# Running the attention-weight stage three tiles behind the scores, where it was two

## The chip, the cores and the metric

The kernel runs on the 8 cores of one Trainium2 chip, each with its own share of the tokens and no exchange between cores. The time is that of the slowest core, in microseconds (us). Each core has TensorE (PE), VectorE (DVE), ScalarE (ACT), GpSimd (POOL) and SyncE (SP); SyncE only issues DMAs here.

## The reference

One layer: a local attention over a window of 17 neighbours, added to the input and normalized, then a mixture of 8 experts with the top two per token plus a shared expert, added and normalized again. The part that matters here is the attention:

```python
scores = jnp.stack([jnp.einsum('blhd,blhd->blh', q,
             k_pad[:, w:w + L].reshape(B, L, H, D)) for w in range(K)], axis=-1) * SCALE
soft_mask = jax.nn.sigmoid((width[..., None] - rel) * sharp[..., None])
attn = jax.nn.softmax(scores - (1.0 - soft_mask) * MASK_PENALTY, axis=-1)
out = sum((attn[..., w][..., None] * v_pad[:, w:w + L].reshape(B, L, H, D) for w in range(K)))
return silu(out @ Wout)
```

with 16384 tokens of width 1024, 16 heads of 64, K = 17. Each core has 2048 tokens.

## The kernel before

A core works through its tokens in two halves of 1024, one after the other, and each half runs all stages: projections q, k and v; the attention loop; the output projection; first normalization and router; five groups of experts; second normalization. A half has 8 tiles of 128 tokens (NT = 8).

All operations go through a small program recorder. It keeps, for each engine, the order in which operations were written down, and adds semaphore waits where a tile or a DRAM tensor is written and read. So the order of the Python code is the order on each engine's queue. Operations of one kind have one line in the profile, that of a helper: L336 matmuls, L342 transposes, L355 ScalarE copies, L351 ScalarE activations, L364 most of VectorE, L328 DMAs.

The attention loop (lines 688 to 749) has three parts for a tile i:
- the scores: knorm(i+2) and qnorm(i+1) on VectorE, transposes, then 32 small matmuls into ps_A and ps_B that give each query 144 keys; three ScalarE copies to swide; two score writes to DRAM (sc_dram, the profile's scdram<-swide; the second waits for the first);
- emit_A(i): a gather (ccg<-scdram) reads the 17 keys of the diagonal band; VectorE and ScalarE make the softmax; a scatter (awdram<-abfc) writes the 17 weights per head back into a band in DRAM;
- emit_B(i): a read-back (R<-awdram for even tiles, kpark<-awdram for odd ones, 576 KB) brings the band as a wide matrix; TensorE transposes it in two rounds, ScalarE copies it, TensorE multiplies it with v, ScalarE copies the result, TensorE transposes it and ScalarE copies it to qpark, where the output projection (lines 765 to 772) reads it.

In iteration i the scores of tile i come first, then emit_B of an earlier tile, then emit_A(i). All five DMAs of an iteration are on SyncE's queue, in the order score write, score write, read-back, gather, scatter. Read-backs use two buffers by parity of the tile. On ScalarE emit_B's copies stand ahead of the exp of emit_A(i). The weights of the output projection are loaded by GpSimd ahead of the loop.

Of the kernel before, what the change touches and what calls it, by code (L numbers as in the profile page):

```python
# [18 lines left out]
NT = 8  # L19
# [199 lines left out]
def build_program():  # L219
# [34 lines left out]
    with contextlib.ExitStack() as st:  # L254
# [72 lines left out]
        def dma(eng, dst, src, tag=""):  # L327
            P.op(eng, lambda e, d=dst, s=src: e.dma_start(out=d, in_=s),  # L328
                 rd=[src], wr=[dst], dma=True, tag=tag)
# [9 lines left out]
        def tr(dst, src, tag=""):  # L339
            b = src.base_partition()  # L340
            strips = (b // 32, (b + src.partition_size() + 31) // 32)
            P.op("tensor", lambda e, d=dst, s=src: e.transpose(d, s, ident[:]),  # L342
                 rd=[src, ident[:]], wr=[dst], tag=tag, strips=strips)
# [80 lines left out]
        for half in range(_HLIM):  # L424
          try:
# [160 lines left out]
            def emit_A(i):  # L586
                dma("sync", ccg[i % 2][:].rearrange("p (h w) -> p h w", h=NH),
                    bass.AP(sc_dram[i].tensor, 0,
                            [[2305, 128], [144, NH], [1, K17]]), tag=f"scg{hx}")
                lg = ccg[i % 2]  # L590
                vop("scalar_tensor_tensor", lg[:],
                    [zb[:, CPT * i:CPT * (i + 1)], -PEN, lg[:]],
                    (ALU.mult, ALU.add), tag=f"lg{hx}")
                lg3 = lg[:].rearrange("p (h w) -> p h w", h=NH)
                P.op("vector",
                     lambda e, o=sm8[:, 0:16], ii=lg3:
                         e.reduce_max(o, ii, axis=AX.X, negate=True),
                     rd=[lg3], wr=[sm8[:, 0:16]], tag=f"mxn{hx}")
                nmb = sm8[:, 0:16].unsqueeze(2).broadcast_to([128, NH, K17])
                vop("tensor_tensor", lg3, [lg3, nmb], (ALU.add,), tag=f"sub{hx}")  # L600
                act(lg[:], lg[:], AF.Exp, tag=f"exp{hx}")
                vop("reduce_sum", sm8[:, 16:32], [lg3], (AX.X,), tag=f"sum{hx}")
                vop("reciprocal", sm8[:, 32:48], [sm8[:, 16:32]], tag=f"rin{hx}")
                rib = sm8[:, 32:48].unsqueeze(2).broadcast_to([128, NH, K17])
                vop("tensor_tensor",
                    abfc[i % 2][:].rearrange("p (h w) -> p h w", h=NH),
                    [lg3, rib], (ALU.mult,), tag=f"anrm{hx}")
                dma("sync",
                    bass.AP(aw_dram[i].tensor, 0,
                            [[2305, 128], [144, NH], [1, K17]]),  # L610
                    abfc[i % 2][:].rearrange("p (h w) -> p h w", h=NH),
                    tag=f"asc{hx}")
# [3 lines left out]
            def emit_B(i):  # L616
                aw = awideP[i % 2]
                dma("sync", aw, aw_dram[i], tag=f"awrb{hx}")
                ao_tm = R1[:, 4096 + 1024 * (i % 2):4096 + 1024 * (i % 2) + 1024]
                for w in range(2):  # L620
                    for hh in range(8):
                        s = 8 * w + hh
                        tr(ps_t0[:, 128 * hh:128 * hh + 128],
                           aw[:, 144 * s:144 * s + 128], tag=f"aT{hx}")
                        tr(ps_t1[0:16, 128 * hh:128 * hh + 128],
                           aw[:, 144 * s + 128:144 * s + 144], tag=f"aTb{hx}")
                    scopy(ATa[w], ps_t0[:], tag=f"aTe{hx}")
                    scopy(ATb[w], ps_t1[0:16, :], tag=f"aTbe{hx}")
                    av = (ps_A[:, 0:512], ps_A[:, 512:1024])[w]
                    for hh in range(8):  # L630
                        s = 8 * w + hh
                        mm(av[:, 64 * hh:64 * hh + 64],
                           ATa[w][:, 128 * hh:128 * hh + 128],
                           R3[:, 1024 * i + 64 * s:1024 * i + 64 * s + 64],
                           True, False, tag=f"av{hx}")
                        mm(av[:, 64 * hh:64 * hh + 64],
                           ATb[w][0:16, 128 * hh:128 * hh + 128],
                           R3[0:16, 1024 * (i + 1) + 64 * s:
                              1024 * (i + 1) + 64 * s + 64],
                           False, True, tag=f"avb{hx}")  # L640
                    scopy(ao_tm[:, 512 * w:512 * w + 512], av, tag=f"aoev{hx}")
                for c in range(8):
                    tr(ps_t0[:, 128 * c:128 * c + 128],
                       ao_tm[:, 128 * c:128 * c + 128], tag=f"aoT{hx}")
                scopy(qpark[:, 1024 * i:1024 * (i + 1)], ps_t0[:],
                      tag=f"aofm{hx}")
# [44 lines left out]
            for i in range(NT):  # L691
                if i + 2 <= NT:
                    knorm(i + 2)
                if i + 1 < NT:
                    qnorm(i + 1)
                qt = bscr[i % 2]
                pst = (ps_t0, ps_t1)[i % 2]
                for c in range(8):
                    tr(pst[:, 128 * c:128 * c + 128], qt[:, 128 * c:128 * c + 128],
                       tag=f"qT{hx}")  # L700
                vop("tensor_scalar", qfm[i % 2][:], [pst[:], gq_c, qbS_c],
                    (ALU.mult, ALU.add), tag=f"qfme{hx}")

                if _S3 < 2:
                    continue
                for s in [x for x in range(NH) if x % 2 == 0] + \
                         [x for x in range(NH) if x % 2 == 1]:
                    if s < 9:
                        dst = ps_A[:, 512 * (s // 3) + 144 * (s % 3):
                                   512 * (s // 3) + 144 * (s % 3) + 144]  # L710
                    else:
                        j = s - 9
                        dst = ps_B[:, 512 * (j // 3) + 144 * (j % 3):
                                   512 * (j // 3) + 144 * (j % 3) + 144]
                    lhs = qfm[i % 2][64 * (s % 2):64 * (s % 2) + 64,
                                     128 * (s // 2):128 * (s // 2) + 128]
                    rhs = R2[64 * (s % 2):64 * (s % 2) + 64,
                             1152 * (s // 2) + 128 * i:1152 * (s // 2) + 128 * i + 144]
                    mm(dst, lhs, rhs, True, False, tag=f"sc{hx}")
                    rhsb = bmask[64 * (s % 2):64 * (s % 2) + 64,  # L720
                                 128 * i:128 * i + 144]
                    mm(dst, lhs, rhsb, False, True, tag=f"scb{hx}")
                if _S3 < 3:
                    continue
                fs_sw = swide[:].ap[0][0]
                srcA = bass.AP(ps_A[:].tensor, int(ps_A[:].offset),
                               [[1536, 128], [512, 3], [144, 3], [1, 144]])
                dstA = bass.AP(swide[:].tensor, 0, [[fs_sw, 128], [432, 3],
                                                    [144, 3], [1, 144]])
                scopy(dstA, srcA, tag=f"scevA{hx}")  # L730
                dma("sync", bass.AP(sc_dram[i].tensor, 0,
                                    [[2304, 128], [1, 1296]]),
                    swide[:, 0:1296], tag=f"scoutA{hx}")
                srcB1 = bass.AP(ps_B[:].tensor, int(ps_B[:].offset),
                                [[1536, 128], [512, 2], [144, 3], [1, 144]])
                dstB1 = bass.AP(swide[:].tensor, 1296, [[fs_sw, 128], [432, 2],
                                                        [144, 3], [1, 144]])
                scopy(dstB1, srcB1, tag=f"scevB{hx}")
                srcB2 = bass.AP(ps_B[:].tensor, int(ps_B[:].offset) + 1024,
                                [[1536, 128], [1, 144]])  # L740
                scopy(swide[:, 2160:2304], srcB2, tag=f"scevB2{hx}")
                dma("sync", bass.AP(sc_dram[i].tensor, 1296,
                                     [[2304, 128], [1, 1008]]),
                    swide[:, 1296:2304], tag=f"scoutB{hx}")
                if i >= 2:
                    emit_B(i - 2)
                emit_A(i)
            emit_B(NT - 2)
            emit_B(NT - 1)

# [362 lines left out]
```

How the kernel before makes its waits and increments, by code:

```python
            def _run(eng):  # L179
                for o in ops:
                    if o.eng != eng_name:
                        continue
                    need = {}
                    for d in o.deps:
                        p = ops[d]
                        pc = chan(p)
                        if not need_edge(p, o):
                            continue
                        m = p if p.inc else p.marker
                        assert m is not None, f"no marker for op {p.i} ({p.tag})"
                        v = m.cnt
                        if need.get(pc, 0) < v:
                            need[pc] = v
                    if o.dma and o.prev_target > 0:
                        if need.get(o.slot, 0) < o.prev_target:
                            need[o.slot] = o.prev_target
                    for pc in sorted(need):
                        v = need[pc]
                        if floors.get(pc, 0) >= v:
                            continue
                        eng.wait_ge(sems[pc], v)
                        floors[pc] = v
                    ins = o.emit(eng)
                    if o.inc:
                        ins.then_inc(sems[chan(o)], 16 if o.dma else 1)
                if eng_name == "sync":
                    for c in sorted(totals):
                        if c != "sync" and floors.get(c, 0) < totals[c]:
                            eng.wait_ge(sems[c], totals[c])
```

## Time and profile before

| what | us |
|---|---|
| median of 2 runs | 2297.19 (2294.84 to 2299.55) |
| the profiled execution | 2304.11 |
| its span on the slowest core (core 4) | 2302.5 |
| shortest span of a core (core 1) | 2280.0 |
| TensorE matmuls busy | 1539.5 (67%) |
| VectorE busy | 542.3 (24%) |
| ScalarE busy | 563.9 (24%) |
| mean granted clock of TensorE, core 4 | 0.774 |

A span is the time from the first to the last instruction of a core. Busy time is summed over instructions, so it can't be read as how well an engine is used; the granted clock is a share of 2.4 GHz. The attention loop takes from about 214 to 545 us in half 0 and from about 1355 to 1691 us in half 1.

### The profile page before, as it was taken

How to read it: one execution, taken by the hardware profiler on the slowest of the kernel's cores; microseconds unless marked ns; L12 is line 12 of the kernel's file. 1: busy time of each engine (PE TensorE's matmuls, PEld its weight loads, DVE VectorE, ACT ScalarE, POOL GpSimd, SP SyncE). 2: the span in 40 equal slices, each digit the busy share in tenths (PEclk: the TensorE clock that was granted, in tenths of full speed). 3: DMA queues.
4: the chain of work that ended last, by engine and by line, in shares of the span. 5: the costliest groups of instructions: out<-in, count | busy, mean ns of one | idle time of the engine just before them, and what ended most of it. 6: DMA issues, size and time to landing. Idle time of an engine off the chain costs nothing.

```text
span 2302.5 us, 22876 instructions; the slowest of 8 cores (2280.0 to 2302.5 us)
## 1 busy us (share of the span) xinstructions
PE 1539.5 (67%) x8492; PEld 787.4 (34%) x8492; DVE 542.3 (24%) x814; ACT 563.9 (24%) x836; POOL 117.5 (5%) x136
## 2 busy tenths in 40 slices
PE   0694254548477989989806932445475779889896
PEld 0342122324433434434303412223234334344342
DVE  0154212101311221212212443211013122212223
ACT  0353122214311202021204531222243202021122
POOL 0120000000200000000001200000002000000000
PEclk9996555557588999999957965555575989999998
DMA  9222212130272535430292222121203625534203
GB/s 229 45 37 48 70 35 69 35 56 1 35 113 37 74 47 82 72 58 1 37 218 43 37 57 61 36 68 35 57 1 53 94 37 74 83 64 74 37 1 110
DMA packets 142341, 139.37 MB, mean 61 GB/s; under 512 B 73239, under 2 KB 106136, under 8 KB 142234
## 3 DMA queue, kind: packets, MB, share of 16 engines
q0 software_dynamic: 60960, 84.55, 23.9%
q1 hardware_dynamic: 76890, 36.60, 6.4%
q10 hardware_dynamic: 4384, 16.78, 2.2%
q8 instruction: 70, 1.15, 0.2%
q14 instruction: 37, 0.30, 0.0%
HBM read 189.36 MB, written 33.10 MB: 97 GB/s over the span
## 4 chain that ended last, share of the span: by engine, by line
PE 62%; DMA 18%; DVE 7%; ACT 6%; issue 5%; another core or an unknown queue 2%; SPq 0%; DVEq 0%; ACTq 0%; POOL 0%; POOLq 0%
PE ps_A L336 38%; PE ps_B L336 14%; PE ps_t L342 9%; DMA scdram<-swide 3%; DVE bscr L364 3%; DMA wpool<-Su 3%; ACT R L355 2%; DMA qpark<-Wd 2%; DMA R<-awdram 2%; DMA wpool<-Wd 2%; DMA wpool<-Sd 1%; DMA wrf<-Wr 1%; DMA bscr<-x 1%; DVE xtm L364 1%
## 5 line engine op out<-in xcount | busy, mean ns | idle before, releaser
L336 PE MATMUL ps_A<-wpool,R 128*128 128x512 bf16 x2176 | 504.6, 386 | 31.5 <-DMA wpool<-Su 18.5
L355 ACT COPY R<-ps_t 128x512 bf16<-128x512 bf16 (+2 forms) x242 | 186.6, 785 | 784.2 <-PE ps_t L342 781.2
L342 PE MATMUL ps_t<-sb_ident,bscr 128*128 128x128 bf16 x1312 | 147.2, 264 | 339.7 <-DVE bscr L364 208.8
L336 PEld LDWEIGHTS ps_A<-wpool,R 128*128 128x128 bf16 x2176 | 210.8, 99 | 279.8 <-issue 52.0
L336 PE MATMUL ps_B<-wpool,R 128*128 128x512 bf16 (+1 forms) x1088 | 238.7, 367 | 42.7 <-DMA wpool<-Sd 26.8
L351 ACT ACTIVATE fscr<-ps_A 128x512 f32<-128x512 f32 x236 | 140.6, 598 | 442.1 <-PE ps_A L336 430.9
L342 PEld LDWEIGHTS ps_t<-sb_ident,bscr 128*128 128x128 bf16 x1312 | 112.9, 119 | 392.5 <-issue 360.1
L336 PE MATMUL ps_A<-qpark,R 128*128 128x512 bf16 x768 | 180.0, 381 | 2.9 <-DVE xtm L364 2.9
L336 PEld LDWEIGHTS ps_B<-wpool,R 128*128 128x128 bf16 x1088 | 101.1, 100 | 167.9 <-issue 58.5
L342 PE MATMUL ps_t<-sb_ident,R 128*128 128x128 bf16 (+1 forms) x384 | 74.5, 289 | 81.8 <-DMA R<-awdram 77.3
L336 PE MATMUL ps_A<-R 128*128 128x64 bf16 (+1 forms) x512 | 86.6, 228 | 57.9 <-ACT R L355 57.9
L336 PEld LDWEIGHTS ps_A<-qpark,R 128*128 128x128 bf16 x768 | 73.0, 98 | 83.1 <-issue 8.0
L342 PE MATMUL ps_t<-sb_ident,kpark 128*128 128x128 bf16 (+1 forms) x256 | 55.5, 281 | 58.1 <-DMA kpark<-awdram 55.6
L364 DVE SCALAR_TENSOR_TENSOR bscr<-ps_B,rwall,fscr 128x512 bf16<-128x512 f32 x64 | 48.0, 751 | 195.5 <-PE ps_A L336 172.8
L364 DVE SCALAR_TENSOR_TENSOR bscr<-ps_A,rwall,fscr 128x512 bf16<-128x512 f32 x64 | 48.0, 751 | 192.2 <-PE ps_A L336 192.2
L336 PEld LDWEIGHTS ps_A<-R 128*128 128x128 bf16 (+1 forms) x512 | 51.4, 100 | 94.9 <-issue 66.4
L336 PE MATMUL ps_B<-qpark,R 128*128 128x512 bf16 x256 | 68.6, 425 | 19.9 <-DMA qpark<-Wd 19.9
L364 DVE SCALAR_TENSOR_TENSOR xtm<-ps_B,xtm 128x512 f32<-128x512 f32 x64 | 41.2, 686 | 158.9 <-PE ps_B L336 156.4
L342 PEld LDWEIGHTS ps_t<-sb_ident,R 128*128 128x128 bf16 (+1 forms) x384 | 35.6, 106 | 117.4 <-issue 87.7
L364 DVE SCALAR_TENSOR_TENSOR ccg<-zb,ccg 128x272 f32<-128x272 f32 x16 | 7.1, 442 | 229.0 <-DMA ccg<-scdram 229.0
L364 POOL CAST bscr<-xtm 128x1024 bf16<-128x1024 f32 x16 | 18.3, 1153 | 832.8 <-DVE xtm L364 780.5
L336 PE MATMUL ps_B<-kpark,R 128*128 128x512 bf16 x256 | 60.5, 379 | 0.0
(133 smaller groups left out, 1295.3 us busy)
## 6 DMA issues: line engine op xcount, KB each, us to landing
scdram<-swide SPq DMA_DIRECT2D x16, 648.0 KB, 2.9
xtm<-x ACTq DMA_DIRECT2D x2, 4096.0 KB, 29.6
wpool<-Wkv POOLq DMA_DIRECT2D x4, 2048.0 KB, 32.6
qpark<-Wg POOLq DMA_DIRECT2D x8, 1024.0 KB, 29.8
kpark<-Wu POOLq DMA_DIRECT2D x8, 1024.0 KB, 35.4
wpool<-Wg POOLq DMA_DIRECT2D x8, 1024.0 KB, 16.2
wpool<-Wu POOLq DMA_DIRECT2D x8, 1024.0 KB, 21.5
qpark<-Wd POOLq DMA_DIRECT2D x8, 1024.0 KB, 11.2
```

Source lines behind the costliest of these rows:

```text
L336: e.matmul(d, l, r, start=s0, stop=s1),
L342: P.op("tensor", lambda e, d=dst, s=src: e.transpose(d, s, ident[:]), rd=[src, ident[:]], wr=[dst], tag=tag, strips=strips)
L351: e.activation(o, i, f, bias=b, scale=s, accum_out=a),
L355: P.op("scalar", lambda e, o=out, i=in_: e.copy(o, i), rd=[in_], wr=[out], tag=tag)
L364: return f(o, *ii, *aa)
```

## The change

In iteration i the loop runs emit_B(i - 3), from iteration 3 on, where it ran emit_B(i - 2), from iteration 2 on. Behind the loop stand three emit_B, of tiles 5, 6 and 7, where there were two.

```diff
-                if i >= 2:
-                    emit_B(i - 2)
+                if i >= 3:
+                    emit_B(i - 3)
                 emit_A(i)
+            emit_B(NT - 3)
             emit_B(NT - 2)
             emit_B(NT - 1)
```

## Rows read from the trace of the kernel before

**Rows 1.** The page's head: span of the slowest core.
```profile
span 2302.5 us, 22876 instructions; the slowest of 8 cores (2280.0 to 2302.5 us)
```

**Rows 2.** Timeline of SyncE's queue, half 0: start us, us, engine, line, DMA.
```profile
227.51 3.43 SPq L328 DMA_DIRECT2D scdram<-swide  x2
233.36 0.37 SPq L328 DMA_DIRECT2D ccg<-scdram  x1
240.86 0.37 SPq L328 DMA_DIRECT2D awdram<-abfc  x1
251.79 3.46 SPq L328 DMA_DIRECT2D scdram<-swide  x2
...
275.73 3.38 SPq L328 DMA_DIRECT2D scdram<-swide  x2
279.37 0.32 SPq L328 DMA_DIRECT2D R<-awdram  x1
282.27 0.37 SPq L328 DMA_DIRECT2D ccg<-scdram  x1
...
314.95 3.45 SPq L328 DMA_DIRECT2D scdram<-swide  x2
...
499.18 0.37 SPq L328 DMA_DIRECT2D awdram<-abfc  x1
499.74 0.76 SPq L328 DMA_DIRECT2D R<-awdram  x1
```

**Rows 3.** The same timeline in half 1, its first iterations.
```profile
1371.59 3.44 SPq L328 DMA_DIRECT2D scdram<-swide  x2
...
1398.61 3.43 SPq L328 DMA_DIRECT2D scdram<-swide  x2
...
1424.96 3.39 SPq L328 DMA_DIRECT2D scdram<-swide  x2
...
1430.99 0.37 SPq L328 DMA_DIRECT2D ccg<-scdram  x1
...
1464.41 3.71 SPq L328 DMA_DIRECT2D scdram<-swide  x2
```

**Rows 4.** Timeline, the softmax subtraction and exp, iterations 0 and 6.
```profile
237.95 0.44 DVE L364 TENSOR_TENSOR ccg<-ccg,sm 128x272 f32<-128x272 f32 x1
238.49 0.43 ACT L351 ACTIVATE ccg<-ccg 128x272 f32<-128x272 f32 x1 [10.10 <-DVE ccg L364]
...
445.20 0.44 DVE L364 TENSOR_TENSOR ccg<-ccg,sm 128x272 f32<-128x272 f32 x1
...
460.98 0.43 ACT L351 ACTIVATE ccg<-ccg 128x272 f32<-128x272 f32 x1
```

**Rows 5.** The chain that ended last, behind the loop: start us, us, what.
```profile
510.03 3.47 PE ps_t L342 x16
...
528.41 3.47 PE ps_t L342 x16
...
545.54 7.25 PE ps_A L336 x24
...
1655.38 3.47 PE ps_t L342 x16
...
1673.77 3.47 PE ps_t L342 x16
...
1690.90 6.31 PE ps_A L336 x24
```

**Rows 6.** Waits of SyncE's queue, 225 to 510 us: us, times, longest.
```profile
SPq L201 <- DMA awdram<-abfc: 6.5, 1, 6.5
```

**Rows 7.** Stretches: length, busy PE, PEld, DVE, ACT, POOL, clock, DMA; last: PE alone.
```profile
510.00:528.40 18.40, 13.40 (x72) 6.99 (x73) 0.00 (x0) 6.00 (x7) 0.00 (x0) 0.50 0.11 29
528.40:545.50 17.10, 13.36 (x73) 7.17 (x74) 0.00 (x0) 4.99 (x6) 0.00 (x0) 0.50 0.00 1
...
549.50:551.50 2.00, 2.00 (x10) 0.98 0.00 0
```

## The prediction

> **What bounds the kernel now.** The page comes first: it gives the span of the profiled core, to which every sum below is added [rows 1]. The change touches only the attention loop over eight token tiles, which runs once in each half of the kernel, so the rest is read from views of those two stretches. The timeline of SyncE's queue comes next, because the loop's score spill, gather, weight scatter and weight read-back are all issued there, in program order. Its score write of iteration i, the first row of each iteration, is the loop's metronome: the distance from one to the next is the period. In half 0 the periods are 251.79 - 227.51 = 24.28 us and 275.73 - 251.79 = 23.94 us where no emit_B is inside (iterations 0 and 1), and 314.95 - 275.73 = 39.22 us where emit_B(0) is inside (iteration 2) [rows 2]. So one emit_B inside the loop costs 39.22 - 23.94 = 15.28 us.
>
> Why it costs anything, although emit_A(i) waits on DMAs meanwhile, is seen on ScalarE. Without an emit_B the exp of emit_A starts 0.1 us after the subtraction it needs (237.95 + 0.44 to 238.49). With one, the subtraction of iteration 6 is done at 445.64 and the exp starts at 460.98, because ScalarE runs in order and emit_B's copies stand ahead of it; VectorE, and with it the next tile's norms, waits behind that exp [rows 4]. The loop is thus a latency chain: scores, copy, spill, read-back, emit_B's TensorE and ScalarE steps, exp, scatter, next scores. No engine is full.
>
> The read-back of iteration 2 (R<-awdram, for emit_B(0)) goes out at 279.37, that is 0.26 us after SyncE has finished issuing the score writes (275.73 + 3.38 = 279.11) [rows 2]. It waits for the score writes' turn in the queue, not for the weight scatter of its own tile, which left 38.5 us before (240.86 is that scatter). That is the point on which the change turns: one more iteration of distance between scatter and read-back has no stall to remove inside the loop.
>
> There is one place where scatter and read-back meet: the end of the loop. The scatter of tile 7 is issued at 499.18, the read-back of tile 6 directly behind it at 499.74, and TensorE starts emit_B(6) only at 510.03, 10.29 us after that issue [rows 2, 5]. The read-back of tile 7 is held on SyncE for 6.5 us by the scatter [rows 6]; emit_B(6) covers this.
>
> **What the change removes.** In each half iteration 2 loses its emit_B and becomes like iteration 1. In half 0 this takes 39.22 us down to 23.94 us: -15.28 us [rows 2]. In half 1 the period with emit_B(0) is 1464.41 - 1424.96 = 39.45 us, but the two periods without one are 27.02 and 26.35 us [rows 3]: there the second score write landed late, and in an iteration without emit_B nothing covers a late gather, while with it the 15.3 us of waiting exp does (460.98 - 445.64). I take the nearer row, 26.35, since it belongs to the same half and the iteration just ahead: 39.45 - 26.35 = -13.10 us. The other end is half 0's clean 23.94, for -15.51 us.
>
> **What it moves inside the loop.** Iterations 3 to 7 each run emit_B of a tile one lower. The instructions, their count and their place are the same: the read-back still stands behind score writes and ahead of the gather on SyncE, the copies still ahead of the exp on ScalarE. Cost nothing, by the same periods. The parity of the read-back buffer flips (R1 and kpark); the kpark one is first written an iteration later, after its readers, so no new wait.
>
> **What it adds at the end.** emit_A(7) ends as now, overlapped by emit_B(4) in the place of emit_B(5). Then three emit_B run instead of two. The first pays what emit_B(6) pays now: the 10.29 us from issue to TensorE stand in both versions. The added one costs the distance between two consecutive emit_B in the tail: 528.41 - 510.03 = 18.38 us in half 0, 1673.77 - 1655.38 = 18.39 us in half 1 [rows 5]. It is dearer than inside the loop by some 3 us because nothing of emit_A lies beside it: VectorE's busy time in that stretch is 0.00 [rows 7]. Behind it the output projection starts directly on TensorE, with its weights loaded long before; nothing there absorbs time, and all later stages move with it.
>
> A new crowding: the read-backs of tiles 5 and 6 both become free to issue behind the scatter, whereas now the second of the pair (tile 7) is held until the scatter has landed. The nearest case in the trace is a score write with a read-back right behind it. From the end of the score issues to the gather, which waits for them, it is 233.36 - 230.94 = 2.42 us without a read-back and 282.27 - 279.11 = 3.16 us with one, in half 1 1430.99 - 1428.35 = 2.64 us [rows 2, 3]. So +0.74 and +0.22; I take 0.6 in half 0, below its row as other iterations there show less, and 0.2 in half 1. The lower end is 0. The upper is a full share, priced among the rivals.
>
> The read-back of tile 7 must now wait for emit_B(5) to finish reading kpark. It goes out at most one emit_B after the first starts and has another whole emit_B, 18.4 us, to land [rows 5]; if that cover were gone it would cost up to the 10.3 us that a read-back takes behind a scatter.
>
> The Trainium skill (DMA: Bandwidth & Descriptors, "Queues, rings and completion order") says that the descriptors of one issuing engine's row are consumed in ring order on each DMA engine. By that rule the crowding would be nearly nothing and the sum 0.8 us smaller; the rows above show a small delay all the same, and the sum goes by them.
>
> **Sum.** Half 0: 18.38 - 15.28 + 0.6 = +3.7 us. Half 1: 18.39 - 13.10 + 0.2 = +5.5 us. Together +9.2 us. The profiled execution took 2304.11 us (span 2302.5, the rest around it), which gives 2313.3; it was 6.9 us above the median of the timed runs, 2297.19, so the forecast against the median is 2306.4 us, +0.4%.
>
> **Rivals.**
> (a) TensorE's clock rises inside the longer tail. For it: TensorE gets 0.50, its 1.2 GHz level, through the whole loop, and 0.98 some 4 us after the dense matmuls of the projection begin [rows 7]; three emit_B are 54 us of near-continuous work where there were 35. If the third ran at the 2.4 GHz level, its 13.4 us of busy time would halve, 6.7 us in each half: 9.2 - 13.4 = -4.2, 2293.0 us. This ends below the time before, and decides from the moment the third emit_B shows a clock above 0.5. Against it: both stretches of the present tail stay at 0.50, 35.5 us on end, with the same pauses for ScalarE's copies in each. Chance 0.06. The Trainium skill (TensorE: Matmul & The Clock Gate, Part 1) says that the clock is throttled by default and that activity releases it; the two rows at 0.50 show that emit_B's kind of activity has not done so here.
> (b) The first tail read-back escapes the scatter. If the 10.29 us were a data wait that one more tile of distance lifts, it would fall by the scatter's 6.5 us, to 3.8 [rows 6]: 9.2 - 13.0 = -3.8, 2293.4 us. Against it: tile 6's read-back does not need tile 7's scatter today either; it goes out 0.56 us behind it and is late in the queue. Tile 5's takes the same position. Chance 0.05.
> (c) The change does nothing: the same emit_B costs in the tail what it costs in the loop, 2297.2 us. It would need a tail step of 15.3, against 18.4 read twice. Chance 0.06.
> (d) The two crowded read-backs, 576 KB each, share the DMA engines evenly, and the first lands later by a whole transfer, 10.29 - 6.5 = 3.8 us, in each half: 9.2 - 0.8 + 7.6 = 16.0, 2313.2 us. For it: nothing holds the second back any more. Against it: the score write with a read-back behind it loses only 0.2 to 0.7. Chance 0.10.
>
> **How the numbers follow.** The forecast has 0.70, which leaves 0.03 for what I do not see. Its own bounds: a clean iteration 2 in half 1 takes 2.4 off and no crowding 0.8, for +6.0; a disturbed one in half 0 (26.35 for 23.94) adds 2.4 and 0.74 of crowding in both halves 0.7, for +12.3. Where the clock rises in the projection varies: its first 24 matmuls took 7.25 and 6.31 us in the two halves [rows 5], 0.9 each way. The two timed runs lie 2.4 from their median. That makes 2299 to 2312; reaching (d) makes 2299 to 2314, which holds 0.8. A change of 2% is about what a measurement of this kernel can tell from none, and is 46 us here: none of the cases comes near it on either side, so within 2% has 0.98 and each side 0.01.
>
> **What would show it.** Right: in both halves of the new profile the third period of score writes is 24 to 27 us and the fourth about 39.5; the first tail read-back takes 9 to 11 us from issue to TensorE; three tail steps of 18.4, 18.4 and 17.1 us at a clock of 0.50. The step for the removed emit_B is wrong if that period is outside 23.9 to 27; the crowding step if TensorE starts more than 1 us later behind the first tail read-back; (a) if any tail step is below 17 us. What would break the whole: a wait of TensorE on awdram between tail steps, or another stage whose length changes.

## Result and profile after

| | before | after |
|---|---|---|
| median of the timed runs | 2297.58 us | 2308.48 us |
| profiled execution | 2304.11 us | 2304.16 us |
| its slowest core, span | core 4, 2302.5 us | core 0, 2302.6 us |
| mean of the eight spans in it | 2290.6 us | 2292.9 us |

The ratio is 1.0045, with a 95% interval of 1.003 to 1.0061: the change costs 10 us, between 7 and 14. The medians take in disturbed executions of both kernels, which the ratio leaves out. The two profiled executions happen to have the same span, so the cost has to be looked for in the stretches that changed, not in the span. The first lines of the new page:

```profile
span 2302.6 us, 22763 instructions; the slowest of 8 cores (2282.9 to 2302.6 us)
```

The timeline of SyncE's queue in half 0, core 0 (start, length, engine, line, DMA), which answers to [rows 2]:

```profile
230.21 3.48 SPq L328 DMA_DIRECT2D scdram<-swide  x2
...
254.34 3.56 SPq L328 DMA_DIRECT2D scdram<-swide  x2
...
278.09 3.50 SPq L328 DMA_DIRECT2D scdram<-swide  x2
283.98 0.37 SPq L328 DMA_DIRECT2D ccg<-scdram  x1
...
301.78 4.27 SPq L328 DMA_DIRECT2D scdram<-swide  x2
306.20 0.33 SPq L328 DMA_DIRECT2D R<-awdram  x1
...
342.46 3.71 SPq L328 DMA_DIRECT2D scdram<-swide  x2
...
484.56 0.37 SPq L328 DMA_DIRECT2D awdram<-abfc  x1
485.09 0.81 SPq L328 DMA_DIRECT2D kpark<-awdram  x1
486.15 0.33 SPq L328 DMA_DIRECT2D R<-awdram  x1
507.22 0.32 SPq L328 DMA_DIRECT2D kpark<-awdram  x1
```

The third period, 301.78 - 278.09 = 23.69 us, has no read-back in it any more; it was 39.22 [rows 2]. The first read-back now stands in the fourth period, which is 40.68 us long. At the end the read-backs of tiles 5 and 6 go out one behind the other at 485.09 and 486.15, behind the scatter, and that of tile 7 only at 507.22: it waits for emit_B(5) to finish with kpark. In half 1, answering to [rows 3]:

```profile
1393.16 3.43 SPq L328 DMA_DIRECT2D scdram<-swide  x2
...
1419.42 3.38 SPq L328 DMA_DIRECT2D scdram<-swide  x2
...
1445.29 3.73 SPq L328 DMA_DIRECT2D scdram<-swide  x2
```

The third period is 25.87 us. The chain that ended last, at the end of both loops (start, length, what), answering to [rows 5]:

```profile
485.09 10.50 DMA kpark<-awdram
...
495.83 3.47 PE ps_t L342 x16
...
514.22 3.47 PE ps_t L342 x16
...
532.60 3.47 PE ps_t L342 x16
...
1629.66 7.66 DMA kpark<-awdram
...
1637.57 3.47 PE ps_t L342 x16
...
1655.95 3.47 PE ps_t L342 x16
...
1674.33 3.47 PE ps_t L342 x16
```

Three tail steps: 18.39, 18.38 and, up to the output projection, about 17.3 us in half 0, the same in half 1. Busy time by stretch over these three (length; PE, PEld, DVE, ACT, POOL; clock; DMA), answering to [rows 7]:

```profile
495.80:514.20 18.40, 13.40 (x72) 7.04 (x73) 0.00 (x0) 6.00 (x7) 0.00 (x0) 0.50 0.17 41
514.20:532.60 18.40, 13.40 (x73) 7.04 (x73) 0.00 (x0) 6.00 (x7) 0.00 (x0) 0.50 0.00 0
532.60:550.00 17.40, 13.45 (x73) 7.25 (x75) 0.00 (x0) 5.16 (x7) 0.00 (x0) 0.50 0.00 1
```

The clock stays at 0.50, the 1.2 GHz level, through all three. So inside the added work nothing is new; it is one more step of the kind that was there. Core 0 stands for the rest with some spread: over the eight cores the third period is 23.7 to 26.0 us in half 0 and 25.5 to 26.0 in half 1, and the fourth 39.4 to 41.5.

To compare kernels more finely than by one core, I use the loop length: from the first score write to the first matmul of the output projection, in the timelines of all 8 cores, averaged. All loop numbers in this table are worked out in that way.

| kernel | loop, half 0 | loop, half 1 | sum | ratio of times to before (95%) |
|---|---|---|---|---|
| before, first profile | 319.6 | 319.8 | 639.4 | 1 |
| before, two more profiles | 318.7, 317.4 | 319.3, 318.3 | 638.0, 635.7 | |
| three behind (the change) | 321.3 | 324.8 | 646.1 | 1.0045 (1.003 to 1.0061) |
| the same, more rounds | 322.5 | 324.8 | 647.3 | 1.006 (1.004 to 1.0081) |
| one behind | 315.0 | 314.3 | 629.3 | 0.9998 (0.9957 to 1.0038) |
| the same, more rounds | 315.7 | 315.8 | 631.5 | 0.9997 (0.998 to 1.0014) |
| four behind | 326.3 | 327.6 | 653.9 | 1.0098 (1.0067 to 1.013) |
| three, first tail read-back early | 312.7 | 315.0 | 627.7 | 0.9954 (0.9937 to 0.9971) |
| two, exp first | 287.3 | 289.0 | 576.3 | 0.9794 (0.9709 to 0.9879) |
| two, read-backs early | 275.5 | 266.7 | 542.2 | 0.958 (0.9528 to 0.9631) |
| three, read-backs early | 280.8 | 279.6 | 560.4 | 0.9656 (0.9609 to 0.9702) |
| two, lagged softmax | 214.9 | 213.9 | 428.8 | 0.9059 (0.9018 to 0.91) |
| three, lagged softmax | 222.0 | 219.3 | 441.3 | 0.9173 (0.9092 to 0.9253) |

Over its profiles the kernel before has a sum of 637.7 us and the changed one 646.7: +9.0 us.

### The profile page after: what moved, and what is told of

It is laid out like the page before. It is cut to its first block, busy times and chain, and to the rows that moved or that the text cites. A ratio compares the mean times of both kernels' runs of the same rounds, so it can differ in the third digit from the quotient of the medians.

```text
span 2302.6 us, 22763 instructions; the slowest of 8 cores (2282.9 to 2302.6 us)
## 1 busy us (share of the span) xinstructions
PE 1531.7 (67%) x8376; PEld 788.6 (34%) x8492; DVE 542.4 (24%) x814; ACT 564.1 (24%) x836; POOL 117.7 (5%) x136
## 3 DMA queue, kind: packets, MB, share of 16 engines
q8 instruction: 70, 1.15, 0.2%
## 4 chain that ended last, share of the span: by engine, by line
PE 61%; DMA 18%; DVE 7%; ACT 6%; issue 5%; another core or an unknown queue 2%; SPq 0%; DVEq 0%; ACTq 0%; POOL 0%; POOLq 0%
PE ps_A L336 37%; PE ps_B L336 14%; PE ps_t L342 9%; DMA scdram<-swide 3%; DVE bscr L364 3%; DMA wpool<-Su 3%; ACT R L355 2%; DMA wpool<-Wd 2%; DMA qpark<-Wd 2%; DMA kpark<-awdram 2%; DMA wrf<-Wr 1%; DMA bscr<-x 1%; DVE xtm L364 1%; DMA wpool<-Sd 1%
## 5 line engine op out<-in xcount | busy, mean ns | idle before, releaser
L336 PE MATMUL ps_A<-wpool,R 128*128 128x512 bf16 x2118 | 498.6, 386 | 36.8 <-DMA wpool<-Su 17.8
L336 PE MATMUL ps_B<-wpool,R 128*128 128x512 bf16 (+1 forms) x1072 | 242.5, 373 | 40.8 <-DMA wpool<-Sd 25.1
L336 PE MATMUL ps_A<-sb_validrow,sb_bkrow 1*128 1x512 f32 (+1 forms) x12 | 8.7, 825 | 79.3 <-DMA sb_validrow<-validrow 64.6
L364 POOL CAST bscr<-xtm 128x1024 bf16<-128x1024 f32 x16 | 18.4, 1155 | 839.0 <-DVE xtm L364 786.6
```

Of the source, the lines that this page charges most:

```text
L336: e.matmul(d, l, r, start=s0, stop=s1),
L364: return f(o, *ii, *aa)
```

## The experiments

**Is the cost one step of a ladder?** Two kernels change nothing but the distance. One behind:

```diff
-                if i >= 2:
-                    emit_B(i - 2)
+                if i >= 1:
+                    emit_B(i - 1)
                 emit_A(i)
-            emit_B(NT - 2)
             emit_B(NT - 1)
```

> emit_B(i - 1) in iteration i, one emit_B behind the loop. My theory: distance itself is worth nothing inside the loop, each emit_B that leaves the tail saves a tail step of 18.4 us and costs what it costs in the loop (15.4 us in half 0, 13 to 14.5 in half 1), so the kernel gains 3 us in half 0 and 4 to 5 in half 1. The only read-back left behind the loop must wait until the scatter of tile 7 has landed, about 7 us, and then 4.4 of its own, 11.5 against 10.3: 1 us back in each half. Sum -5 to -7 against the kernel before, about 2291.5 us. Rival (distance is slack): with one iteration between scatter and read-back the read-back waits for the scatter in every iteration, periods grow by some us, slower than the kernel before.

The ratio was 0.9998, with a sign that the interval leaves open, so this kernel and the changed one were run more often:

> One behind once more, since its first times left the sign open (0.9998, 0.9957 to 1.0038) while its loops had shortened by 10 us in the trace. By the loop lengths 8 to 10 us below the kernel before, a ratio of about 0.996; if the other stages give it back, 1.000.

> The changed kernel on the same chip in the same rounds. Its loops had grown by 6.8 us in the trace and its time by 10 us: a ratio of 1.003 if the loops are all, 1.0045 as first measured if something outside them adds 3 us.

The loops of one behind are 8.4 and 6.2 us shorter than the 637.7 of two behind, as expected, but the time is the same, 0.9997, between 4.6 us less and 3.2 us more. The expectation in times is missed. The periods rule the rival out: with one iteration of distance they average 39.4 to 41.4 us, those of two behind 39.3 to 40.8, so no read-back waits for the scatter in the loop. Where the scatter does bite is the end, where the read-back of tile 7 has nothing to hide behind. The chain of one behind, core 0, half 0:

```profile
516.04 8.04 DMA awdram<-abfc
...
524.24 3.35 DMA kpark<-awdram
...
527.83 3.47 PE ps_t L342 x16
```

The scatter lands after 8.0 us, and the read-back behind it needs 3.35 alone (from its issue to TensorE 3.6 us here, 3.5 to 6.5 over the cores). Averaged over cores and profiles, it is 11.3 us from the scatter's issue to TensorE in half 0 and 9.7 in half 1, as against 10.9 and 8.4 in the kernel before. This is the 1 us that was expected. Why the 6 to 8 us of shorter loops do not show in the time stays open: outside the loops the profiled executions take 1652.0 and 1649.4 us on average of the cores, 1651.2 in the first profile of before and 1646.7 in both of the change, so executions differ there by nearly as much as the effect. The changed kernel was again slower, 1.006. Its expectation had 1.003 if the loops were all and 1.0045 if something outside them adds to it; the interval takes in only the second, and what that something is stays open too.

Four behind:

```diff
-                if i >= 2:
-                    emit_B(i - 2)
+                if i >= 4:
+                    emit_B(i - 4)
                 emit_A(i)
+            emit_B(NT - 4)
+            emit_B(NT - 3)
             emit_B(NT - 2)
             emit_B(NT - 1)
```

> emit_B(i - 4) in iteration i, four emit_B behind the loop. My theory: one more step of the same kind as the change, +3 us in half 0 and +4 to +5 in half 1, so 7 to 9 above the changed kernel, about 2316 us; the fourth period falls to 24 to 26 us, the tail has four steps of 18.4, 18.4, 18.4, 17.1 at a clock of 0.50. Rival (the clock rises in a long tail): the fourth step is shorter than 17 us. Rival (the change cost something once, at the start or through the crowded read-backs): the same time as the changed kernel.

The time is 1.0098 of the kernel before, 12 us above the changed kernel where 7 to 9 were expected, though with a wide interval, and the loops have grown by 7.2 us over the mean of the two profiles of three behind: a second step like the first in the loops. The fourth period is 24.5 and 26.4 us on average. Busy time of TensorE over the four tail steps of core 0 in half 0 (length, busy, clock):

```profile
491.70:563.80 72.10, 53.39 (x288) 0.50 0.07 19
```

72 us of emit_B end to end, TensorE busy 74% of it, and the clock does not rise. The rival of a rising clock falls for four as for three.

**What is the read-back at the end of the loop waiting for?** In the changed kernel the read-back of tile 5 is moved ahead of emit_A(7), so that it is issued ahead of the scatter:

```diff
                 if i >= 3:
+                    emit_RB(i - 3)
                     emit_B(i - 3)
+                if i == NT - 1:
+                    emit_RB(NT - 3)
                 emit_A(i)
             emit_B(NT - 3)
+            emit_RB(NT - 2)
             emit_B(NT - 2)
+            emit_RB(NT - 1)
             emit_B(NT - 1)
```

(emit_RB(i) is the read-back DMA, taken out of emit_B.)

> The changed kernel, but the read-back of tile 5 is issued ahead of emit_A(7), and so ahead of the scatter of tile 7. My theory: the 8 to 11 us from issue to TensorE at the end of the loop are time in the queue behind the scatter; with the read-back ahead of it, emit_B(5) follows emit_B(4) on TensorE directly, the first tail step starts 10 to 12 us earlier in each half, the later read-backs land beneath it: -20 to -24 us against the changed kernel, about 2286 us, 12 below the kernel before. Rival: a data wait or the load of the DMA engines keeps it late, little gain.

Timeline, core 0, half 0, the end of emit_B(4) and the start of emit_B(5):

```profile
492.05 1.01 ACT L355 COPY qpark<-ps_t 128x1024 bf16<-128x1024 bf16 x1 [0.82 <-PE ps_t L342]
...
493.20 3.46 PE L342 MATMUL ps_t<-sb_ident,kpark 128*128 128x128 bf16 x16 [1.25 <-ACT qpark L355]
...
494.98 0.37 SPq L328 DMA_DIRECT2D awdram<-abfc  x1
```

emit_B(5) starts 1.15 us after the copy that ends emit_B(4) has begun, and before the scatter is even issued. The loops shrink from 646.7 to 627.7 us, -19.0, and the ratio of the two kernels to before, 0.9954 against 1.0045, is -21 us. So the 7 to 13 us behind the scatter were not a wait for data: they come from standing behind the scatter. They were not idle waiting for a turn either. All DMAs of core 0 in two stretches, first the changed kernel behind the scatter, then one behind with a read-back alone (stretch, length; clock; DMA share, GB/s):

```profile
488.00:491.00 3.00, 0.50 0.84 49
...
525.00:527.00 2.00, 0.50 0.87 290
```

From 3 us after its issue at 485.09 the read-back moves, and the DMA engines are as busy as for a read-back alone, but at a sixth of its rate. Whether the landing writes of the scatter or something else slows it, and so whether another queue would spare it, was not tried. The place was the same at a distance of two, and the change did not touch it.

**What makes an emit_B in the loop cost 15 us?** In the kernel before, emit_A(i) is written ahead of emit_B(i - 2), the read-back left in its place:

```diff
                 if i >= 2:
-                    emit_B(i - 2)
+                    emit_RB(i - 2)
                 emit_A(i)
-            emit_B(NT - 2)
-            emit_B(NT - 1)
+                if i >= 2:
+                    emit_B(i - 2)
+            emit_RB(NT - 2)
+            emit_B(NT - 2)
+            emit_RB(NT - 1)
+            emit_B(NT - 1)
```

> The kernel before (two behind), with emit_A(i) written ahead of emit_B(i - 2), the read-back left where it was: on ScalarE the exp of tile i stands ahead of emit_B's copies, nothing else moves. My theory: what makes an emit_B cost 15.3 us in the loop is that the exp, and so VectorE's norms of the next tile, wait behind its copies. With the exp first, VectorE is done with the norms about 17 us after the score write, emit_B's copies start at +11.5 instead of +8, TensorE ends emit_B at about +28, and the next tile's transposes and scores take 8.4 from there: periods of about 36 us in the place of 39.4, five a half, -30 us, about 2267 us. Rival (TensorE's own order is what costs, emit_B stands ahead of the next transposes): with emit_B starting later the periods get longer, 40 us or more.

Timeline of core 0, iteration 2:

```profile
288.62 0.44 DVE L364 TENSOR_TENSOR ccg<-ccg,sm 128x272 f32<-128x272 f32 x1
289.15 0.43 ACT L351 ACTIVATE ccg<-ccg 128x272 f32<-128x272 f32 x1 [10.78 <-DVE ccg L364]
289.49 1.89 ACT L355 COPY R<-ps_t 128x1024 bf16<-128x1024 bf16 x2
```

The exp follows its subtraction at once, where it had waited 15.3 us [rows 4], and emit_B's first copies follow the exp. The ratio is 0.9794, -47 us against the expected -30, with an interval from -28 to -67; the loops are 61.4 us shorter. The third to sixth periods average 35.1, 36.5, 35.0 and 36.7 us in half 0, as expected; with the shorter seventh that is -17 us in the loop's periods. The rest of half 0's -31.3 us is at its end, which the expectation had left out: emit_B(5) now runs behind emit_A(7), and covers the slow read-back behind the scatter. TensorE's waits from 467 to 530 us show no DMA any more:

```profile
PE ps_A L336 <- ACT R L355: 9.5, 11, 1.0
PE ps_t L342 <- ACT qpark L355: 2.5, 2, 1.2
PE ps_t L342 <- ACT R L355: 0.8, 3, 0.3
```

The rival falls, since the periods got shorter. But the theory is only a part of the answer: a period with an emit_B still takes 35.0 to 36.7 us on average in half 0, 11 to 13 above one without. The place of the exp is worth about 4 of the 15 us.

**Does an earlier read-back need the greater distance?** In the kernel before and in the changed one, the read-back is issued ahead of the tile's score writes; here for two behind:

```diff
+                if i >= 2:
+                    emit_RB(i - 2)
                 fs_sw = swide[:].ap[0][0]
...
                 if i >= 2:
                     emit_B(i - 2)
                 emit_A(i)
+            emit_RB(NT - 2)
             emit_B(NT - 2)
+            emit_RB(NT - 1)
             emit_B(NT - 1)
```

> The kernel before (two behind), with the read-back of emit_B(i - 2) issued ahead of tile i's score writes instead of behind them. My theory: the 7.9 us between the score write and emit_B's first transpose (275.73 to 283.64) are the queue and the read-back itself; issued ahead they vanish, emit_B, and with it the exp behind its copies, come 8 us earlier, periods with an emit_B fall from 39.4 to about 31.4, six exps a half, about -95 us, 2200 us. The distance of two is already enough for it, since the scatter it needs is 35 us old. Rival (the read-back is not what starts emit_B): no gain.

> The same early read-back in the changed kernel (three behind). My theory: the distance gives the read-back nothing that two does not; an emit_B in the loop now costs only 31.4 - 24 = 7.4 us while one in the tail still costs 18.4, so three behind is 11 us a half slower than two behind with the same early read-back, some +22 us, about 2222 us: the price of the change grows with a cheaper loop. Rival (early read-backs need the greater distance): faster than two behind.

Two behind: 0.958, -96 us, loops -95.5. Three behind: 0.9656, 17.5 us slower, with loops 18.2 us longer; expected were 22. Apart from the seventh, periods with an emit_B are 30.6 to 32.7 us on average, as forecast, so the place of the read-back is worth about 8 of the 15 us. The cost of the greater distance has doubled, as the theory wants it: the cheaper an emit_B is in the loop, the dearer it is to move one out. Both rivals fall. One thing was not as I had it. SyncE's queue of two behind, core 1:

```profile
301.14 0.37 SPq L328 DMA_DIRECT2D awdram<-abfc  x1
301.67 0.81 SPq L328 DMA_DIRECT2D kpark<-awdram  x1
312.07 3.97 SPq L328 DMA_DIRECT2D scdram<-swide  x2
```

The read-back now goes out right behind the previous tile's scatter, 10.4 us ahead of the score write, and the chain shows 10.69 us for it. It still does not wait for data, but behind the scatter it is slow, and it lands just in time.

**A version that beats both.** If the loop is a chain of round trips through DRAM, the lever is to leave a trip more time, without moving emit_B out of the loop. The gather is issued where it was; the softmax on it is computed one iteration later, between the q transposes and the scores, and the read-back is issued first thing in an iteration (shortened):

```diff
             for i in range(NT):
+                if i >= 2:
+                    emit_RB(i - 2)
...
+                if i >= 1:
+                    emit_A(i - 1)
                 for s in [x for x in range(NH) if x % 2 == 0] + \
...
-                if i >= 2:
-                    emit_B(i - 2)
-                emit_A(i)
-            emit_B(NT - 2)
-            emit_B(NT - 1)
+                emit_G(i)
+                if i >= 1:
+                    emit_S(i - 1)
+                if i >= 2:
+                    emit_B(i - 2)
+            emit_RB(NT - 2)
+            emit_A(NT - 1)
+            emit_S(NT - 1)
+            emit_B(NT - 2)
+            emit_RB(NT - 1)
+            emit_B(NT - 1)
```

(emit_G is the gather, emit_S the scatter, emit_A what lies between them.)

> A version meant to beat both: the gather of tile i is issued behind its score writes as now, but the softmax of tile i (the rest of emit_A) is computed in iteration i + 1, between the q transposes and the scores, with its scatter behind the gather of i + 1; the read-back of emit_B(i - 2) is issued at the start of iteration i; at the end the read-back of tile 6 goes out ahead of the scatter of tile 7. No round trip through DRAM is then waited for inside an iteration. My theory: a period is the 17 us of emit_B on TensorE and ScalarE and the 8.4 us from the next tile's transposes to its score write, 26 us where it was 39.4, and 10 to 14 us in the iterations without emit_B; about -65 us a half, 2165 us. Rival (the DMAs, now closer together, become the bound): periods of 32 us or more.

> lag_two with emit_B three behind. My theory: an emit_B in this loop costs about 26 - 12 = 14 us, in the tail 18.4, so three behind is again slower, by about 4 us a half, 8 in all. Rival (distance is slack, and in a short loop two iterations are not enough for scatter and read-back): faster than lag_two.

0.9059: 216 us less than before, against 130 expected, with loops 208.9 us shorter. Three behind is again slower, so its rival falls: loops +12.5 us against 8 expected, and 0.9173 in time, 26 us by the ratios, with intervals that just touch. Of these 26 the loops explain half. The page's chart of the whole run, for two behind (TensorE's granted clock in 40 slices, tenths):

```profile
span 2086.8 us, 22880 instructions; the slowest of 8 cores (2060.8 to 2086.8 us)
...
PEclk9999555566699999999956975555758899999998
```

Timeline of SyncE on core 2 in an iteration with emit_B:

```profile
291.48 3.39 SPq L328 DMA_DIRECT2D scdram<-swide  x2
297.66 0.37 SPq L328 DMA_DIRECT2D ccg<-scdram  x1
298.14 2.05 SPq L328 DMA_DIRECT2D awdram<-abfc  x1
305.91 0.33 SPq L328 DMA_DIRECT2D R<-awdram  x1
318.13 3.38 SPq L328 DMA_DIRECT2D scdram<-swide  x2
```

The period is 26.65 us, as forecast for these; over the cores it averages 31, 27, 25 and 27 us in half 0 in the four like it, so the rival of 32 us or more falls. The rest of the gain was not in my sum: the two iterations without emit_B take 13.5 and 15 us, 20 less together than the 48.3 before, the seventh period 22.7 for 33.6, and from the last score write to the output projection it is 55 us where it was 79, as the exp and the read-back of tile 6 are no longer waited for there. The clock in the loops is 0.5 as before; the gain is waiting that has gone, since the busy times are the same (PE 1538.4 us, 1539.5 before).

**How sure is the loop length of the kernel before?** The profile of before was 7 us above its timed runs, so it was profiled twice more.

> The kernel before, profiled once more: the profile shown lies 7 us above the timed runs (mean span of its cores 2290.6, of the timed runs 2283 to 2285), and so do, perhaps, its loops. If the excess sits in the loops, they measure 315 to 317 us here instead of 319.6 and 319.8, and the change costs 9 to 10 us in the loops by this profile, with one behind level with two behind. If it sits elsewhere, the loops are 319 to 320 again.

> The same once more, to see the scatter of the loop lengths from one execution to the next.

The sums were 638.0 and 635.7, 639.4 the first time. Neither is as short as the 630 to 634 that the expectation gives for an excess in the loops, so at most 1 to 4 of the 7 us sat there, and the loop length is good to some 2 us. Of these two executions only the loops are used.

## Why the prediction was right, and where it missed

- **Nothing to remove in the loop.** Shown: one, two, three and four behind have nearly the same periods with an emit_B, 39.0 to 43.4 us on every core (the seventh, ahead of the iteration without norms, 33.0 to 35.9).
- **Removed, half 0: -15.28 us.** The third period fell from 39.3 to 24.3 us on average of the cores, -15.0; 25.1 in the second profile of the change. Core 0's 23.69 lies just outside the 23.9 to 27 that the prediction had named, the averages inside.
- **Removed, half 1: -13.10 us.** The average fell from 40.4 to 25.8, -14.6. The choice of the nearer row for the new period (26.35) was right; the miss, 1.5 us, was in the old one, since core 4 had 39.45 where other cores had up to 42.0.
- **Added, a tail step of 18.4 us.** Measured 18.38 to 18.39 in both halves.
- **Why an emit_B costs 15 us in the loop.** The size was right, the reason given only in part: the exp behind the copies is worth about 4 us, the read-back behind the score writes about 8.
- **Moved inside the loop: nothing.** Over all profiles the periods other than the third are 1.5 us longer in half 0 and 2.0 in half 1. One kernel's own loop sum varies by 3.7 us between profiles, so this may be scatter; it was not pursued.
- **Crowding of the read-backs, +0.6 and +0.2 us.** This step failed; no delay is seen. From issue to TensorE the first tail read-back took 11.1 us on average of the cores in half 0 and 7.9 in half 1 before, 10.4 and 7.7 after. In half 1 the averages of all five profiles lie between 7.7 and 7.9, which leaves no room for 0.2; in half 0 they vary by more than 1 us within one kernel (9.8 to 11.1 before, 8.6 and 10.4 after), which would hide 0.6. The score write was the wrong neighbour: what slows the read-back here is the scatter, and that stands ahead in both versions. The Trainium skill (DMA: Bandwidth & Descriptors, "Queues, rings and completion order") has descriptors consumed in ring order on each DMA engine, and a first read-back that is not measurably later for the one issued behind it agrees.
- **The first tail read-back at 9 to 11 us.** True of the average of half 0 in the first profile (10.4), though of its cores six have 10.7 to 11.8 and two 7.4 and 7.9; not of half 1 (7.4 to 7.9). It had been read from one core and one half.
- **The sum, +9.2 us.** The loops grew by 9.0 us. Over all profiles the removed emit_B gave -14.8 and -14.6 us (forecast -15.3 and -13.1), the stretch from the last score write to the output projection +16.6 and +18.2 (forecast, with the crowding, +19.0 and +18.6), the other periods +1.5 and +2.0 (forecast nothing). The end is 2.8 us cheaper than forecast, the rest 2.6 dearer, so it is partly luck that +9.2 came so near. The times say +10.3 us, and +14 in the second set of runs.
- **The rivals.** (a), the clock: 0.50 in every tail step, for 54 and for 72 us. (b), the read-back escapes the scatter: it did not; it does when it is issued ahead of it, which is worth 19 to 21 us. (c), no cost: outside both intervals. (d), even sharing: the first read-back came no later.

What made it right in the main is that each emit_B was priced in its two places from rows that the old trace already held; the small terms beside these two cancelled.

## What to carry to other kernels

Before a consumer is put further behind its producer, look whether it waits for the data at all, or only for its own DMA's turn: in this loop a read issued 0.3 us behind the previous DMA of its queue had no data wait that distance could lift. Moving a stage out of a pipelined loop into its tail costs what it costs alone less what it cost inside, and that price grows when the stage gets cheaper inside: 9.0 us of loop length here, 18.2 with early read-backs, 12.5 with the lagged softmax. The lever in a loop of DRAM round trips is the order on the in-order engines and queues: which small operation stands behind a long chain (the exp), and which read stands behind a slow scatter.

## What the runs showed of the hardware that was not expected

- A read-back of 576 KB takes as little as 3.35 us alone, and 7 to 13 us to TensorE when it is issued 0.5 us behind a scatter of 68 KB, 34 bytes at a place. Behind the scatter it moves at 49 GB/s, with the DMA engines as busy as at 290 GB/s alone. The small transfer holds the large one up; a second large one issued behind the first does not measurably delay the first.
- Through 72.1 us of emit_B end to end, transposes and small matmuls with pauses of about 1 us, the granted clock is 0.50, with TensorE busy for 53.4 us of them. The output projection's dense matmuls, which start at 549.95 in the changed kernel, see 0.60 up to 552 and 1.00 behind it. Core 0, TensorE alone (stretch, length; busy; clock; DMA share, GB/s):

```profile
549.90:552.00 2.10, 2.05 (x6) 0.60 0.00 0
552.00:554.00 2.00, 2.00 (x12) 1.00 0.00 0
```

- The iterations without emit_B have two lengths, about 24 and about 26 us, by core and half, in all kernels but the two with a lagged softmax. In the longer ones a score write or the gather lands some 2 us later. What sets it was not tried; an iteration with an emit_B has room for it, as its exp waits some 15 us for ScalarE anyway.
